# Opening and closing lists around the steady table of a four-layer graph network, and four wide products at the head of TensorE's program

### Which function is being tuned?

```python
h = relu(layernorm(x)); x = x + L0(h, adj)      # relu([h, adj@h / deg] @ W.T)
h = relu(layernorm(x)); x = x + L1(h, adj)      # relu(sum over k of T^k h Wk[k] + bk[k]),
                                                # T = adj * exp(leaky_relu(si + sj + ab)) / row sum
h = relu(layernorm(x)); x = x + L2(h, adj)      # hyperconv(layernorm(relu(hyperconv(h)))) + h
h = relu(layernorm(x)); x = x + L3(h, adj)      # softmax(q . (adj @ k) / 16) * (h @ Wv)
```

### What does the change do?

Each engine's program becomes an opening list of (piece, graph), then the steady table over fewer steps, then a closing list with graphs counted from the end (-1 is the last). The pieces that run once move from the tables into the opening lists. In these lists graph 0's first-layer pieces stand ahead of most weight pieces, and in the closing lists pieces of the last graphs are interleaved in another order than the table's. The steady tables keep their order and lags. At the head of TensorE's program four products of the identity with four copies of itself (512 columns each) are written to a PSUM bank that nothing reads at that time; no output depends on them.

```diff
+WARM = 4
-DEPTH = 11

-def run_steps(step, graphs):
-    for t in range(graphs + DEPTH):
+def run_steps(step, graphs, opening, first, last, closing):
+    for piece, n in opening:
+        piece(Graph(n, n % SLOTS))
+    for t in range(first, graphs + last):
         step(t, t % SLOTS)
+    for piece, n in closing:
+        piece(Graph(graphs + n, (graphs + n) % SLOTS))

 # SyncE
+opening = ((load, 0), (load_gates, 0), (load, 1), (load_hops, 0), (load, 2), (load_scores, 0),
+    (load_w2, 0), (load_rows, 0), (load, 3), (load_bias, 0), (load_v, 0), (load_w1, 0),
+    (load_qk, 0), (load, 4), (load_mask, 0), (load, 5), (load, 6))
-    for piece, back in ((load_rows, 0), (load_scores, 0), (load_gates, 0), (load_w2, 0),
-        (load_v, 0), (load_mask, 0), (load_hops, 0), (load_w1, 0), (load_bias, 0),
-        (load_qk, 0), (store, 11), (load, 0)):
+    for piece, back in ((store, 11), (load, 0)):
-run_steps(step, G)
+run_steps(step, G, opening, 7, 2, closing)

 # ScalarE
+opening = ((adj_hi_copy, 0), (edge_columns, 0), (hi_gates, 0), (norm0, 0), (adj_hi_copy, 1),
+    (l0_copies, 0), (edge_scale, 0), (gb_copy, 0), (s_hi_copy, 0), (norm0, 1), (agg_scale, 0),
+    (hi_k2u, 0), (adj_hi_copy, 2), (l0_copies, 1), (hi_k10, 0), (norm1, 0), (edge_scale, 1),
...
+run_steps(step, G, opening, 4, -1, closing)

 # VectorE
+opening = ((incidence, 0), (degree, 0), (edge_clamp, 0), (edge_inv, 0), (degree_clamp, 0),
+    (stats0, 0), (edge_hi_part, 0), (mean0, 0), (degree, 1), (degree_clamp, 1), (lo_gates, 0),
+    (stats0, 1), (h0_lo, 0), (degree, 2), (mean0, 1), (incidence, 1), (edge_clamp, 1),
...
-    for piece, back in ((fill_scores, 0), (scale_w2, 0), (sum_bias, 0), (lo_w1, 0),
-        (lo_gates, 0), (lo_k2u, 0), (lo_k10, 0), (node_clamp, 4), (result, 9), (stats1, 3),
+    for piece, back in ((node_clamp, 4), (result, 9), (stats1, 3),
...
+run_steps(step, G, opening, 6, 1, closing)

 # TensorE
+@once
+def busy_clock():
+    pe.wait_ge(ident_done, 1)
+    ident4 = ident[:].rearrange("p (a n) -> p a n", a=1).to_broadcast([P, 4, P])
+    for n in range(WARM):
+        group(A2[:, :], [(ident[:], ident4)])
-pe.wait_ge(ident_done, 1)
+opening = ((busy_clock, 0), (l0_transposes, 0), (l0_gates, 0), (l0_incidence, 0),
+    (score_products, 0), (l0_aggregate, 0), (l0_transposes, 1), (beta_product, 0),
+    (h1_transposes, 0), (l0_gates, 1), (l1_product2, 0), (l1_spread, 0), (l0_incidence, 1),
+    (l0_aggregate, 1), (l1_products10, 0), (l1_transpose, 0), (l1_hop1, 0), (l0_transposes, 2),
+    (l1_hop2, 0), (score_weights, 0), (h1_transposes, 1), (l0_incidence, 2), (l0_gates, 2),
+    (l1_product2, 1), (l1_spread, 1), (l0_aggregate, 2), (l1_products10, 1), (l0_transposes, 3),
+    (l1_transpose, 1), (l1_hop1, 1), (l1_hop2, 1))
+closing = ((l2_smooth, -5), (h1_transposes, -3), (l0_gates, -2), (l3_spread, -8),
...
+    (l3_aggregate, -3), (l2_out, -1), (l3_spread, -3), (h3_transposes, -2), (l3_products, -2),
+    (l3_aggregate, -2), (l3_spread, -2), (h3_transposes, -1), (l3_products, -1),
+    (l3_aggregate, -1), (l3_spread, -1))
-    for piece, back in ((score_products, 0), (beta_product, 0), (score_weights, 0),
-        (l2_smooth, 4), (h1_transposes, 2), (l0_gates, 1), (l3_spread, 7), (l1_product2, 2),
+    for piece, back in ((l2_smooth, 4), (h1_transposes, 2), (l0_gates, 1), (l3_spread, 7),
+        (l1_product2, 2),
...
+run_steps(step, G, opening, 4, -1, closing)
```

More of the change, by code:

```diff
@@ L333, in store @@
                 sp.dma_start(out[g.n], y[:, g.s2, :]).then_inc(y_stored[g.s2], 16)
+            opening = ((load, 0), (load_gates, 0), (load, 1), (load_hops, 0), (load, 2), (load_scores, 0),
+                (load_w2, 0), (load_rows, 0), (load, 3), (load_bias, 0), (load_v, 0), (load_w1, 0),
+                (load_qk, 0), (load, 4), (load_mask, 0), (load, 5), (load, 6))
+            closing = ((store, -9), (store, -8), (store, -7), (store, -6), (store, -5), (store, -4),
+                (store, -3), (store, -2), (store, -1))
             def step(t, k):
-                for piece, back in ((load_rows, 0), (load_scores, 0), (load_gates, 0), (load_w2, 0),
-                    (load_v, 0), (load_mask, 0), (load_hops, 0), (load_w1, 0), (load_bias, 0),
-                    (load_qk, 0), (store, 11), (load, 0)):
+                for piece, back in ((store, 11), (load, 0)):
                     if (g := in_flight(t, k, back, G)):
                         piece(g)
-            run_steps(step, G)
+            run_steps(step, G, opening, 7, 2, closing)
             for i in range(2):
@@ L448, in base_sum @@
                     .then_inc(base_done, 1)
+            opening = ((adj_lo_part, 0), (rstd0, 0), (edge_lo_part, 0), (degree_scale, 0), (shift0, 0),
+                (rstd0, 1), (degree_scale, 1), (shift0, 1), (x1_sum, 0), (rstd1, 0), (shift1, 0),
+                (edge_lo_part, 1), (adj_lo_part, 1), (rstd0, 2), (degree_scale, 2), (shift0, 2), (x1_sum, 1),
+                (rstd1, 1), (shift1, 1), (x1_bias, 0), (edge_lo_part, 2), (x1_bias, 1), (rstd0, 3),
+                (degree_scale, 3), (adj_lo_part, 2), (shift0, 3), (x2_sum, 0), (base_x, 0), (x1_sum, 2),
+                (rstd2, 0), (shift2, 0), (rstd1, 2), (shift1, 2), (edge_lo_part, 3), (x2_sum, 1), (rstd0, 4))
+            closing = ((x1_bias, -3), (hidden_scale, -6), (shift3, -7), (base_beta, -5), (adj_lo_part, -2),
+                (rstd2, -4), (base_h2, -5), (degree_scale, -1), (x1_sum, -2), (shift0, -1), (edge_lo_part, -1),
+                (rstd1, -2), (shift2, -4), (h3m_lo_part, -7), (shift1, -2), (base_sum, -5), (x2_sum, -3),
+                (base_x, -4), (rstd4, -5), (hidden_scale, -5), (base_beta, -4), (rstd2, -3), (shift2, -3),
+                (adj_lo_part, -1), (base_h2, -4), (rstd3, -6), (shift3, -6), (x1_bias, -2), (base_sum, -4),
+                (base_x, -3), (x1_sum, -1), (rstd4, -4), (hidden_scale, -4), (base_beta, -3), (rstd1, -1),
+                (shift1, -1), (x2_sum, -2), (h3m_lo_part, -6), (base_x, -2), (rstd2, -2), (shift2, -2),
+                (rstd3, -5), (x1_bias, -1), (shift3, -5), (rstd4, -3), (hidden_scale, -3), (base_h2, -3),
+                (rstd3, -4), (shift3, -4), (base_h2, -2), (base_sum, -3), (h3m_lo_part, -5), (x2_sum, -1),
+                (rstd2, -1), (shift2, -1), (base_beta, -2), (rstd4, -2), (base_x, -1), (h3m_lo_part, -4),
+                (base_sum, -2), (hidden_scale, -2), (rstd3, -3), (shift3, -3), (rstd4, -1), (hidden_scale, -1),
+                (base_h2, -1), (h3m_lo_part, -3), (rstd3, -2), (shift3, -2), (base_beta, -1),
+                (h3m_lo_part, -2), (base_sum, -1), (rstd3, -1), (shift3, -1), (h3m_lo_part, -1))
             def step(t, k):
@@ L456, in step @@
                         piece(g)
-            run_steps(step, G)
+            run_steps(step, G, opening, 5, 0, closing)
         @block.scalar
@@ L624, in softmax @@
                 act.activation(e_col[:], w_col[:], ACT.Exp, bias=neg_max[:]).then_inc(e_col_done, 1)
+            opening = ((adj_hi_copy, 0), (edge_columns, 0), (hi_gates, 0), (norm0, 0), (adj_hi_copy, 1),
+                (l0_copies, 0), (edge_scale, 0), (gb_copy, 0), (s_hi_copy, 0), (norm0, 1), (agg_scale, 0),
+                (hi_k2u, 0), (adj_hi_copy, 2), (l0_copies, 1), (hi_k10, 0), (norm1, 0), (edge_scale, 1),
+                (h1_hi, 0), (norm0, 2), (gb_copy, 1), (g2s_copy, 0), (hi_w1, 0), (scores, 0), (agg_scale, 1),
+                (s_hi_copy, 1), (transition, 0), (trans_copy, 0), (q1_copy, 0), (l0_copies, 2), (norm1, 1),
+                (edge_scale, 2), (h1_hi, 1), (s_hi_copy, 2), (gb_copy, 2), (g2s_copy, 1), (hi_w2, 0),
+                (scores, 1), (agg_scale, 2), (norm0, 3), (transition, 1), (adj_hi_copy, 3), (trans_copy, 1),
+                (l0_copies, 3), (q1_copy, 1), (norm1, 2), (norm2, 0), (hi_mv, 0), (sh_hi_copy, 0), (h1_hi, 2),
+                (edge_scale, 3), (gb_copy, 3), (g2s_copy, 2), (scores, 2), (s_hi_copy, 3), (agg_scale, 3))
@@ new lines, in _ @@
+            closing = ((transition, -3), (h3_hi, -7), (hidden_relu, -5), (trans_copy, -3), (norm0, -1),
+                (h3_mask, -7), (q1_copy, -3), (l0_copies, -1), (norm2, -4), (norm1, -2), (h1_hi, -2),
+                (sh_hi_copy, -4), (t_copy, -7), (adj_hi_copy, -1), (edge_scale, -1), (gb_copy, -1),
+                (g2s_copy, -2), (scores, -2), (norm2, -3), (sz_hi_copy, -5), (transition, -2),
+                (hidden_relu, -4), (trans_copy, -2), (norm3, -6), (agg_scale, -1), (sh_hi_copy, -3),
+                (s_hi_copy, -1), (q1_copy, -2), (softmax, -7), (h3_hi, -6), (h3_mask, -6), (norm1, -1),
+                (sz_hi_copy, -4), (h1_hi, -1), (hidden_relu, -3), (t_copy, -6), (g2s_copy, -1), (norm2, -2),
+                (norm3, -5), (sh_hi_copy, -2), (softmax, -6), (scores, -1), (h3_mask, -5), (transition, -1),
+                (h3_hi, -5), (trans_copy, -1), (q1_copy, -1), (sz_hi_copy, -3), (norm3, -4), (t_copy, -5),
+                (hidden_relu, -2), (softmax, -5), (norm2, -1), (h3_hi, -4), (h3_mask, -4), (sh_hi_copy, -1),
```

(94 more changed lines are left out.)

### What did one profiled run look like?

How to read it: one execution, slowest core, us unless ns; L and a number is a source line. 1 busy time by engine, 2 the same in 40 slices (tenths; PEclk the granted TensorE clock), 3 DMA queues, 4 the chain that set the end, 5 groups by cost and what they waited for, 6 DMA issues and landing times.

```text
span 1556.9 us, 37417 instructions
## 1 busy us (share of the span) xinstructions
PE 1512.5 (97%) x9768; PEld 1344.2 (86%) x9768; DVE 1393.3 (89%) x6035; ACT 1259.1 (81%) x3723; POOL 1302.1 (84%) x2707
## 2 busy tenths in 40 slices
PE   4899999999999999999999999999999999999996
PEld 3688888888888888888888988888888888889885
DVE  4699999999999999999999999999999999999985
ACT  2588888888888888888888888888888888888884
POOL 1588888888888888888888888888888888888873
PEclk8899999999999999999999999999999999999998
DMA  4011111111111111111111111111111111111100
GB/s 142 21 32 32 34 40 32 37 37 32 41 33 32 42 32 32 42 32 33 41 32 37 37 32 40 35 32 42 32 32 42 32 33 41 32 37 37 30 15 17
DMA packets 78752, 57.02 MB, mean 37 GB/s; under 512 B 9168, under 2 KB 78160, under 8 KB 78544
## 3 DMA queue, kind: packets, MB, share of 16 engines
q1 hardware_dynamic: 78544, 54.63, 11.5%
HBM read 37.82 MB, written 16.78 MB: 35 GB/s over the span
## 4 chain that ended last, share of the span: by engine, by line
PE 96%; DVE 2%; ACT 1%; POOL 1%; issue 0%; DMA 0%; SPq 0%; DVEq 0%; ACTq 0%; POOLq 0%
PE bank L955 87%; PE bank L1030 2%; PE bank L1003 2%; PE bank L1096 2%; PE bank L1114 1%; PE bank L1046 1%; PE bank L1051 1%; DMA w_raw<-w2t 0%; SPq L273 0%; DVE stats L725 0%; DVE sz_lo L883 0%; ACT w_hi L466 0%; DVE w_lo L645 0%; ACT sz_hi L599 0%; DVE prod L901 0%
## 5 line engine op out<-in xcount | busy, mean ns | idle before, releaser
L366 POOL TENSOR_TENSOR rstd<-mean_var,minus_half 128x1 f32<-128x1 f32 x640 | 348.2, 550 | 28.5 <-DVE mean_var L730 28.4
L511 ACT ACTIVATE h<-x,shift,rstd 128x256 f32<-128x256 f32 x384 | 229.8, 599 | 41.0 <-POOL shift L380 34.5
L955 PE MATMUL bank<-w_hi,h1t_hi 128*128 128x258 f32 (+1 forms) x512 | 184.7, 361 | 0.3 <-DVE h1t_lo L827 0.3
L422 POOL TENSOR_TENSOR x<-hop_max,x1b 128x256 f32<-128x256 f32 x128 | 94.7, 740 | 99.8 <-DVE hop_max L867 99.8
L955 PE MATMUL bank<-w_lo,h1t_hi 128*128 128x258 f32 (+1 forms) x512 | 175.2, 342 | 0.0
L955 PE MATMUL bank<-w_hi,h1t_lo 128*128 128x258 f32 (+1 forms) x512 | 173.5, 339 | 0.0
L725 DVE BATCH_NORM_STATS2 stats<-x 128x6 f32<-128x256 f32 x384 | 161.5, 421 | 1.7 <-POOL x L397 1.6
L397 POOL TENSOR_TENSOR x<-agg_relu,x_in 128x256 f32<-128x256 f32 x128 | 94.1, 735 | 81.7 <-ACT agg_relu L546 81.7
L955 PE MATMUL bank<-w_hi,sz_hi 128*128 128x256 f32 x512 | 153.5, 300 | 3.6 <-DVE sz_lo L883 3.6
L955 PE MATMUL bank<-w_hi,sz_lo 128*128 128x256 f32 x512 | 143.4, 280 | 0.0
L955 PE MATMUL bank<-w_lo,sz_hi 128*128 128x256 f32 x512 | 143.0, 279 | 0.0
(11 more groups left out here) (169 smaller groups left out, 6194.1 us busy)
## 6 DMA issues: line engine op xcount, KB each, us to landing
x_in<-x SPq DMA_DIRECT2D x128, 128.0 KB, 2.1
out<-y SPq DMA_DIRECT2D x128, 128.0 KB, 1.9
adj_t<-adj_tr SPq DMA_DIRECT2D x128, 64.0 KB, 1.9
adj_in<-adj SPq DMA_DIRECT2D x128, 64.0 KB, 1.8
w<-wk SPq DMA_DIRECT2D x3, 256.0 KB, 5.5
w<-w0t SPq DMA_DIRECT2D x2, 256.0 KB, 3.9
w_raw<-w2t SPq DMA_DIRECT2D x1, 512.0 KB, 5.8
w<-w1t SPq DMA_DIRECT2D x1, 512.0 KB, 7.2
```

The lines of the kernel that those rows point to most:

```text
L366: pool.tensor_tensor(r, mean_var[n][:, g.s, 1:2], minus_half[:], ALU.pow)\
L422: pool.tensor_tensor(x2[:, g.s, :], hop_max[:, g.s2, :], x1b[:, g.s2, :], ALU.add)\
L511: act.activation(dst, src, ACT.Relu, bias=shift[n][:, g.s:g.s + 1], scale=rstd[n][:, g.s:g.s + 1]).then_inc(done, 1)
L955: mm = pe.matmul(dst, a, b, start=start and i == 0, stop=stop and i == len(pairs) - 1, skip_group_check=not (start and stop))
```

### What were the times without the change?

| | |
|---|---|
| median of 3 runs | 1558.79 us (1557.55 to 1558.85) |
| the profiled execution's own time | 1558.75 us |
| its span in the trace | 1556.9 us |
| mean granted TensorE clock | 0.988 of full speed |
| busy, TensorE matmul | 1512.5 us (97%) |
| busy, VectorE | 1393.3 us (89%) |
| busy, GpSimd | 1302.1 us (84%) |
| busy, ScalarE | 1259.1 us (81%) |

### What was predicted before the run?

The prediction took the steady table to be bound by TensorE, with time lost only at head and tail. Gains of 21 us at the head and 6 at the tail, 27 off 1558.8, gave 1532 us, range 1518 to 1545.

### What happened to the run time?

New time over old: 0.9866, so faster.

| | before | after |
|---|---|---|
| median | 1558.17 us (1557.42 to 1558.85, 4 runs) | 1537.42 us (1535.43 to 1538.79, 4 runs) |
| profiled execution | 1558.75 us, span 1556.9 us | 1536.87 us, span 1535.1 us |
| mean granted TensorE clock | 0.988 | 0.996 |
| TensorE matmul busy | 1512.5 us (97%) | 1509.8 us (98%) |

The ratio of the times is 0.9866, with a 95% interval of 0.9849 to 0.9883: 20.75 us faster by the medians, 21.8 us by the spans of the two profiles.

What follows compares the result with a forecast made beforehand.

Steps and rivals of the forecast that it cites:

- The prediction's step on the head: First 80 us: graph 0's transposes at 7 to 8 us, graph 1's last hop near 40, about 21 us gained.
- the weight work would take something back: Opening: weight splits move between graph pieces and take back some of the gain; no size given.
- the clock only that it may rise a little: First 80 us: TensorE's granted clock, 0.83 before, may rise a little; no gain in us given.
- The term that was mis-sized: Last 49 us: interleaving the last graphs more tightly returns about 6 of the 18 us lost.
- The forecast that it would be untouched: Steady table: the change leaves it as it is, TensorE busy all 24.00 us from 104 to 128; no gain.
- The rival that the engines enter it with less lead over each other: Steady table: TensorE waits 0.3 us more in some 120 steps, 36 us in all, giving 1568; chance of slower 0.05.

### Why was the prediction right, and where its terms were off?

The measured outcome is 20.75 us less, 1558.17 to 1537.42 us; forecast were 27 us less, 21 of them at the head and 6 at the tail, and a range (1518 to 1545 us) that held the measured time.

**The main cause: graph 0 no longer stands behind the weights, neither in the load queue nor in the engines' lists.** Its first transposes on TensorE came at 8.19 instead of 27.58 us, and the lead of 19.4 us that this gave at graph 20 was still 19.1 us at the last graph's first transposes. Two conditions had to hold together. With the weight loads alone put ahead of graph 0's loads again, the kernel took 1554.1 us, 4 us below the kernel before and 16.6 above the changed one; with the weight pieces put first again on ScalarE, VectorE and TensorE, and graph 0's loads kept ahead, it took 1559.5 us, and with both 1558.7 us. Since all three keep the closing lists, which are worth some 2.5 us, each of the two by itself takes away nearly the whole gain of the head.

**The prediction's step on the head was right in its mechanism and within 2 us in its size.** It read from the chain of waits that VectorE's weight work held graph 0's first statistic until 24.71 us, put the transposes at 7 to 8 us (they came at 8.19) and the last hop of graph 1 near 40 us (it came at 41.87), and took 21 us for the gain (19.7 at that hop, 19.4 at graph 20). It named graph 0's loads among what goes first, but laid the delay to VectorE alone: the loads had been issued only from 11.71 us on, behind all weight loads, and putting them first proved as necessary as the order on VectorE. It was also right that the weight work would take something back within the opening: VectorE stood for a bias load until 20.24 us, and TensorE waited 1.00 us for what came behind it.

**Where the 19.4 us came from.** Up to graph 0's last-layer transposes (88.41 us before, 69.02 after), TensorE's idle times in the timeline add up to 30.1 us before and 13.05 after: 17.05 us. Outside them it spent 58.3 us before and 56.0 after; 6.25 of those after, from 1.94 to 8.19 us, are the identity products, so the same work (some 265 records in either kernel) took 8.6 us less. It ran faster: the granted clock of the first 80 us rose from 0.83 to 0.96, and 1.7 of the 8.6 us fell to the 16 products for the score columns, of which eight took 1.69 us among the kernel's first records and take 0.91 now. The sum of the three is 17.05 + 8.6 - 6.25 = 19.4. The two transposes between which this is reckoned, before and after, and the clock (the figure behind the bracket) from 30 to 40 us, before and after:

```profile
88.41 0.38 PE L1096 MATMUL bank<-ident,h 128*128 128x128 f32 x2
69.02 0.38 PE L1197 MATMUL bank<-ident,h 128*128 128x128 f32 x2
30.00:40.00 10.00, 5.97 (x18) 0.50 0.07 20
30.00:40.00 10.00, 7.67 (x39) 1.00 0.03 10
```

The prediction had said of the clock only that it may rise a little, and put no number to the weight work that moves in between the graph pieces. From graph 0's transposes to graph 1's last hop took 34.0 us before and 33.7 after: the one-off products of TensorE that now fall into that stretch, 8.3 us, were made up by fewer waits (8.2 instead of 10.7 us) and by the higher rate. That these two terms, neither of them in the sum, nearly cancelled is luck.

**The identity products are a small part.** Left out of the changed kernel, they cost 2.6 us by the medians (1540.0 against 1537.4), with overlapping intervals; added to the kernel before alone, they changed nothing (ratio 0.9996, 0.9987 to 1.0006), since TensorE idled 4.37 and 3.41 us again before graph 0 and the clock from 30 to 40 us was 0.50 as before. They end at 8.35 us, 1 us after graph 0's rows are ready at 7.30, but that delay costs nothing: the first product with weights waits for a split and starts at 10.36 us with them and at 10.40 without. What they buy is the rate of the products behind them: 0.23 us instead of 0.43 from one start to the next.

**The term that was mis-sized is the tail.** Of the 18 us lost there against the steady pace, the prediction took 6 to be recoverable; the closing lists returned 2.4 to 2.7. With the closing lists undone, the time from the last graph's first transposes to the end was 61.5 us, against 59.1 with them and 61.7 in the kernel before. The step that failed was to take interleaving as the remedy for all of the idle time without asking what the last graphs share. Only 10.2 of the 18 us were waits of TensorE in the kernel before; 4.0 us lay behind its last record, where its order changes nothing, and that stayed at 4.0. Of the 10.2 us, 8.1 are left. The last graphs go one after another through the last layer's PSUM bank: graph 126's transposes start at 1519.50 us and graph 127's at 1525.08 us, each after a wait of about 1 us for the softmax of the graph ahead, and when graph 127 is in that layer no other graph's work is left to fill TensorE. The new order did shorten the way from graph 122's transposes in that layer to graph 127's, from 43.8 to 36.8 us, but it brought graph 122 there 12.2 us after graph 127's first transposes instead of 7.8, which took 4.5 of the 7.1 us back. That this chain bounds the tail is read from the traces and was not put to a run of its own; whether a second bank for that layer would shorten it was not tried.

**The steady table.** The forecast that it would be untouched held: TensorE was busy 24.00 of 24 us in it, before and after, and the lead changed by 0.24 us over 107 graphs. The rival that the engines enter it with less lead over each other and lose 0.3 us in each step was wrong.

### What carries over to other kernels?

Where the main loop is saturated, setup work that stands ahead of the first tile's work delays all that follows, so look for the first tile's first instruction on the bottleneck engine and move setup behind it, to the point of its first use. The order has to be changed in the load queue and in every engine's list at once: here either one alone kept at most 4 of 21 us, closing lists included. A lead won at the head of a saturated loop arrived at its end undiminished (19.4 and 19.1 us). The tail, in which the last graphs pass one shared buffer in turn, gained only 2.4 to 2.7 us from a new order.

### What did the runs show of the hardware?

- TensorE's first records run at half rate, and the granted clock does not show it. In the kernel without identity products the records of 512 columns start 0.43 us apart at 10.96 us, the spacing that other stretches have at a granted clock of 0.50 (0.43 us at 30 us in the kernel before, 1.2 GHz), while the row of 10 to 15 us says 1.00; at the full clock (2.4 GHz) they start 0.23 us apart. For the first microseconds of this program the spacing of equal records tells the rate, and the row does not. The Trainium skill says that the throttled state is the default and that activity releases it ("TensorE: Matmul & The Clock Gate", Part 1: The HAM clock gate); the slow first records agree, the row's 1.00 does not show it.
- The clock lost in an idle stretch costs beyond the stretch. With the weight loads put ahead again, TensorE idled 15.6 us and restarted at 0.50. Graph 0's last-layer transposes came 17.8 us later than in the changed kernel (86.81 against 69.02 us): 13.5 us of that are more idle time, and 4.0 us are the same records at a lower rate.
- The same opening lists gave a lead of 19.4 us in one profile and 17.6 us in another, in which the granted clock was 0.83 to 0.88 from 30 to 60 us instead of 1.00. The same records up to graph 0's last-layer transposes took 3.3 us longer there; 1.6 us of that were made up by shorter identity products and less idle time. So a few microseconds of the head depend on when the clock falls. That this is also what makes the worth of the identity products uncertain is likely, but not shown.
